# Row words by TensorE transposes, score weights first, and words behind their values in a graph attention kernel

### What is the reference?

```python
h = (x @ W.T + b).reshape(N, H, DH).transpose(1, 0, 2)     # N 6144, H 8, DH 64
a = einsum('hnd,hdk->hnk', h, aw)
scores = leaky_relu(a[:, :, 0][:, :, None] + a[:, :, 1][:, None, :], 0.2)
p = softmax(where(adj > 0, scores, -1e9), axis=2)
out = einsum('hij,hjd->hid', where(adj > 0, p, 0), h)
x = layernorm(x + out.transpose(1, 0, 2).reshape(N, H * DH))
```

### What was edited?

- Row words: for every head TensorE transposes them from `s_word` into `s_ps` (for head 1 at step 30, for later heads at tile 8 of the head before); `place_words` of ScalarE is gone. The load of `s_sb` for head 1 is issued after raw tile 24 rather than after all loads; later ones no longer wait for a placing.
- Front: the weights of the scores are loaded (in four parts) and multiplied first, no projection stands before them, and 16 projections stand among the scores, two after tile 2 and then one after every third tile.
- Values: the packs of row and column words stand before the first scaling; the 16 early values are scaled in steps 4 to 19, one each, beside the late one; attention of head 0 runs from step 6 (43 tiles by the last step, words 5 ahead) rather than from step 4 (45 tiles, 6 ahead).
- Masks: 14 more of the 48 are made by VectorE. Raw slots: 7 rather than 4, which leaves 8 word slots at first, and the rest from word 41.
- The groups in which the denominators are split, and the waits that guard the mask and word slots, are set anew to match. The score weights now take each quarter of `w_n` as it lands.
- End: moments of the first seven heads after the last word, VectorE adds the sums of the last head straight from PSUM, and the last head has 17 rather than 18 words by way of ScalarE and GpSimd.

```diff
--- before.py
+++ after.py
@@ -19,23 +19,21 @@
 PER_BANK = RT // BANKS
 SC = 2 * HEADS
 XS = 8
-RAW = 4
+RAW = 7
 RING = 15
 SIXTEEN = (2, 5, 8, 11, 14, 16, 19, 22, 25, 28, 31, 33, 36, 39, 42, 45)
 SEVENTEEN = (2, 4, 7, 10, 13, 16, 18, 21, 24, 27, 30, 32, 35, 38, 41, 44, 46)
...
 FOURTEEN = (3, 7, 11, 15, 19, 22, 25, 28, 31, 34, 37, 40, 43, 46)
-POOL_TILES = (FOURTEEN, SIXTEEN, SEVENTEEN, SIXTEEN, SEVENTEEN, SIXTEEN, SEVENTEEN, EIGHTEEN)
+POOL_TILES = (FOURTEEN, SIXTEEN, SEVENTEEN, SIXTEEN, SEVENTEEN, SIXTEEN, SEVENTEEN, SEVENTEEN)
 DVE_TILES = tuple(tuple(k for k in range(TILES) if k not in tiles) for tiles in POOL_TILES)
-FIRST = 3
-PROJECTS_AT = tuple(k for k in range(FIRST, 46) if k % 7 in (3, 6))
-EARLY = FIRST + len(PROJECTS_AT)
+PROJECTS_AT = (2,) + tuple(range(2, 46, 3))
+EARLY = len(PROJECTS_AT)
 LATE = TILES - EARLY
...
-EARLY_STEPS = tuple(LEADING + 27 * i // EARLY for i in range(EARLY))
+EARLY_STEPS = tuple(LEADING + i for i in range(EARLY))
 VALUES_OF = tuple((EARLY + j,) + tuple(i for i in range(EARLY) if EARLY_STEPS[i] == j) for j in range(LATE))
 VALUES_AT = tuple(i for step in VALUES_OF for i in step)
 PLACE_OF = tuple(VALUES_AT.index(k) for k in range(TILES))
@@ -53,43 +51,31 @@
 BANK_OF = tuple(bank_of(k) for k in range(TILES))
 DVE_REST_EVERY = 4
-TAKES_FIRST, TAKES_AFTER = 11, 5
+TAKES_AFTER = 4
 YS = 4
-DVE_MASKS = 6
-ATTENDS_FROM, ATTENDS_UNTIL = 4, 45
-WORDS_AHEAD = 6
+MASKS_FIRST = 6
+MASKS_OF_DVE = tuple(range(MASKS_FIRST)) + tuple(range(8, TILES, 3))
+ATTENDS_FROM, ATTENDS_UNTIL = 6, 43
+WORDS_AHEAD = 5
 EDGE = 9
-PLACE_FIRST_AT = 30
-S_WORDS_AT = 3
+SPREAD_FIRST_AT = 30
+S_WORDS_AT = 0
+ROWS_STORED_AT, WORDS_LOADED_AT = 20, 24
 SPREAD_AT = 2
...
 OWN_AFTER = (28, 30, 43, 45, 47, 47)
 BIASED_AT = (20, 21, 27, 28, 30, 31)
 OWN_SLOTS = 2
-PLACE_AT = 34
-WARMING = 16
+NEXT_SPREAD_AT = 8
+WARMING = 10
+X_FIRST = 3
 TAKE_AT = 12
...
 OUT_AT = 29
-EARLY_MOMENTS_AT = 41
 NORMED_BY_ACT = (2, 1)
 PS_S = 4
...
-    return min(TILES, DVE_MASKS + 7 * j // 4)
+    return min(TILES, MASKS_FIRST + 7 * j // 4)
 def dens_for(m):
...
@@ -319,6 +311,13 @@
                 if i >= RAW:
                     wait_mask(sp, i - RAW)
                 sp.dma_start(raw[:, i % RAW, :], adj_tiles[VALUES_AT[i]]).then_inc(raw_loaded[i % RAW], 16)
+            def load_words(h):
+                if h >= 2:
+                    sp.wait_ge(excess_set, words_before(POOL_TILES, h - 1) + 1)
+                sp.dma_start(s_sb[:, h % 2, :], t["s_rows"][h * RT:(h + 1) * RT, :].rearrange("t i -> (t i)").unsqueeze(0)
+                             .broadcast_to([P, ROWS])).then_inc(s_loaded, 16)
             def store_own(k):
                 sp.wait_ge(biased, k + 1)
@@ -333,37 +332,29 @@
                     sp.wait_ge(own_stored, 16 * (k // OWN_SLOTS * OWN_SLOTS))
                 sp.dma_start(own_rows(k), t["x"][k * P:(k + 1) * P, :]).then_inc(own_loaded[k % OWN_SLOTS], 16)
-            load_x(0)
+            sp.dma_start(small[:, :], t["small"]).then_inc(small_loaded, 16)
+            for b in range(FB):
+                sp.dma_start(w_n[:, b, :], t["w_n"][b * P:(b + 1) * P, :]).then_inc(wn_loaded[b], 16)
+            for i in range(X_FIRST):
+                load_x(i)
             for kb in range(KB):
                 sp.dma_start(w_t[:, kb, :], t["w_t"][kb * P:(kb + 1) * P, :]).then_inc(wt_loaded[kb], 16)
-            sp.dma_start(small[:, :], t["small"]).then_inc(small_loaded, 16)
-            for i in range(1, FIRST):
-                load_x(i)
-            sp.dma_start(w_n, t["w_n"].rearrange("(b f) k -> f b k", f=P)).then_inc(wn_loaded, 16)
-            for i in range(FIRST, XS):
+            for i in range(X_FIRST, XS):
                 load_x(i)
...
                 load_raw(i)
+                if i == ROWS_STORED_AT:
+                    sp.wait_ge(rows_out, 1)
+                    sp.dma_start(t["s_rows"], s_rows[:, :]).then_inc(rows_stored, 16)
+                if i == WORDS_LOADED_AT:
+                    sp.wait_ge(rows_stored, 16)
+                    load_words(1)
                 for k in range(RT):
                     if OWN_AFTER[k] == i:
                         load_own(k)
...
             sp.wait_ge(projected, TILES)
...
@@ -426,24 +417,27 @@
                                                 start=kb == 0 and x_part + w_part == 0, stop=kb == KB - 1 and x_part == 1)
                 last.then_inc(projected, 1)
-            def spread_words():
+            def spread_words(h):
+                if h == 1:
+                    pe.wait_ge(scaled, PLACE_OF[max(k for k in range(TILES) if BANK_OF[k] >= PS_H)] + 1)
+                if h >= 2:
+                    pe.wait_ge(dve_words, words_before(DVE_TILES, h - 1))
                 for k in range(RT):
-                    last = nc.tensor.transpose(s_ps[0][:, k * P:(k + 1) * P], s_word[:, k:k + 1].broadcast_to([P, P]), ident[:, :])
+                    last = nc.tensor.transpose(s_ps[h % 2][:, k * P:(k + 1) * P], s_word[:, h * RT + k:h * RT + k + 1].broadcast_to([P, P]),
+                                               ident[:, :])
                 last.then_inc(s_spread, 1)
-                nc.tensor.transpose(ps_rows, s_word[:, :], ident[:, :]).then_inc(rows_turned, 1)
+                if h == 0:
+                    nc.tensor.transpose(ps_rows, s_word[:, :], ident[:, :]).then_inc(rows_turned, 1)
...
                 nc.tensor.matmul(s_ps[0][:, 0:4 * P], warm[:, 0:P], warm[:, :], start=True, stop=True)
-            for i in range(FIRST):
-                project_tile(i)
             make_score_weights()
             pe.wait_ge(wa_split, 2)
-            i = FIRST
+            i = 0
             for k in range(TILES):
                 score_tile(k)
-                if k in PROJECTS_AT:
+                for _ in range(PROJECTS_AT.count(k)):
                     project_tile(i)
                     i += 1
@@ -491,7 +485,9 @@
                     find_tops()
                 if j == SPREAD_AT:
                     pe.wait_ge(words_packed, 1)
-                    spread_words()
+                    spread_words(0)
+                if j == SPREAD_FIRST_AT:
+                    spread_words(1)
                 if j == ATTENDS_FROM:
                     pe.wait_ge(scaled, LEADING)
                 for m in range(attended, attended_by(j)):
@@ -506,6 +502,8 @@
                     pe.wait_ge(sums_out, h - 1)
                 edge = EDGE if h == HEADS - 1 else 0
                 for m in range(TILES - edge):
+                    if m == NEXT_SPREAD_AT and h + 1 < HEADS:
+                        spread_words(h + 1)
                     attend(h, m)
                 for b in range(BANKS if edge else 0):
                     for m in range(TILES - edge, TILES):
...
@@ -574,20 +565,23 @@
                         act.wait_ge(den_set, 1)
                         nc.scalar.activation(every_value[:, first:end, :, DH], den_g[:, first:end, :], ACT.Copy).then_inc(dens_led, 1)
...
+            for i in range(X_FIRST):
+                lead_x(i)
             for kb in range(KB):
...
             taken = 0
-            for i in range(1, TILES):
+            for i in range(X_FIRST, TILES):
                 lead_x(i)
-                if taken < EARLY and i >= (TAKES_FIRST + taken if taken < FIRST else min(PROJECTS_AT[taken - FIRST] + TAKES_AFTER, TILES - 1)):
+                if taken < EARLY and i >= min(PROJECTS_AT[taken] + TAKES_AFTER, TILES - 1):
                     take_h(taken)
                     taken += 1
+            for i in range(taken, EARLY):
+                take_h(i)
             act.wait_ge(step_set, 2)
             nc.scalar.activation(spare_act[:, :], eps[:, :], ACT.Exp)
             act.wait_ge(args_set, 1)
@@ -595,20 +589,19 @@
             act.wait_ge(args_set, 2)
             nc.scalar.activation(g[:, :, :].rearrange("p t h -> p (t h)"), r_arg[:, :], ACT.Exp, scale=ALPHA).then_inc(exps_set, 1)
             nc.scalar.activation(r_expo[:, :], r_arg[:, :], ACT.Exp, scale=1.0 - ALPHA).then_inc(exps_set, 1)
-            masks, seen = DVE_MASKS, 0
+            masks, seen = MASKS_FIRST, 0
             for j in range(LATE):
+                if j == S_WORDS_AT:
+                    take_words()
                 for m in values_of_step(j):
                     lead_values(m)
-                if j == S_WORDS_AT:
-                    take_words()
                 for i in range(masks, masks_by(j)):
-                    make_mask(i)
+                    if i not in MASKS_OF_DVE:
+                        make_mask(i)
                 masks = masks_by(j)
...
                     act.wait_ge(s_placed, 1)
-                if j == PLACE_FIRST_AT:
-                    place_words(1)
                 for m in range(seen, words_by(j)):
                     if m in POOL_TILES[0]:
                         excess(0, m)
@@ -619,11 +612,9 @@
                     excess(0, k)
                     lift(0, k)
             for h in range(1, HEADS):
-                act.wait_ge(s_placed, h + 1)
```

(131 more changed lines are left out.)

### Where does the old version spend its time?

How to read it: one execution, slowest core, us unless ns; L and a number is a source line. 1 busy time by engine, 2 the same in 40 slices (tenths; PEclk the granted TensorE clock), 3 DMA queues, 4 the chain that set the end, 5 groups by cost and what they waited for, 6 DMA issues and landing times.

```text
span 439.7 us, 12967 instructions; the slowest of 8 cores (430.4 to 439.7 us)
## 1 busy us (share of the span) xinstructions
PE 369.5 (84%) x5633; PEld 282.4 (64%) x5633; DVE 343.1 (78%) x473; ACT 342.5 (78%) x473; POOL 327.1 (74%) x276
## 2 busy tenths in 40 slices
PE   6899989887777877979878998988989889798781
PEld 2555554344444444545668988988889889797771
DVE  2478988885546157327699999999999999999864
ACT  3545673578596478744799999999999999999943
POOL 2555983346475367466789999999999998999961
PEclk9969999989999799869999999999999989999988
DMA  7958987566566255601510101001001000000003
GB/s 187 307 154 202 244 226 233 146 212 187 173 169 203 78 176 158 190 0 51 156 63 3 39 3 28 14 3 37 3 3 40 1 39 4 1 3 3 1 1 144
DMA packets 19176, 42.70 MB, mean 97 GB/s; under 512 B 2176, under 2 KB 2224, under 8 KB 19120
## 3 DMA queue, kind: packets, MB, share of 16 engines
q1 hardware_dynamic: 19120, 41.88, 32.8%
HBM read 39.23 MB, written 2.65 MB: 95 GB/s over the span
## 4 chain that ended last, share of the span: by engine, by line
PE 30%; POOL 30%; ACT 20%; DVE 8%; DMA 5%; issue 5%; SPq 1%; POOLq 0%; DVEq 0%
POOL word L888 20%; PE acc L425 10%; PE acc L475 9%; ACT word L531 7%; ACT word L537 6%; PE s_ps L425 5%; PE acc L477 5%; DVE word L711 3%; DMA x_in<-x_t_dram 3%; POOL place L898 3%; POOL place L893 3%; ACT mask L521 3%; ACT place L571 2%; DVE y L692 2%; POOL res L923 1%
## 5 line engine op out<-in xcount | busy, mean ns | idle before, releaser
L475 PE MATMUL acc<-place,word 128*128 128x130 f16 x2304 | 215.6, 223 | 51.8 <-POOL word L888 26.3
L475 PEld LDWEIGHTS acc<-place,word 128*128 128x128 bf16 x2304 | 205.0, 99 | 63.3 <-POOL word L888 31.9
L711 DVE SCALAR_TENSOR_TENSOR word<-s_ps,r_word,mask 128x768 f32<-128x768 f32 x253 | 236.9, 1002 | 3.1 <-ACT s_sb L542 2.8
L888 POOL TENSOR_TENSOR word<-word,mask 128x768 f32<-128x768 f32 x131 | 202.3, 1573 | 28.5 <-ACT word L537 26.6
L477 PE MATMUL acc<-place,word 128*128 128x65 f16 x2304 | 213.4, 194 | 0.0
L477 PEld LDWEIGHTS acc<-place,word 128*128 128x128 f16 x2304 | 204.3, 99 | 2.6
L531 ACT ACTIVATE word<-s_sb,neg_r_word 128x768 f32<-128x768 f32 x131 | 121.9, 936 | 0.9 <-PE acc L477 0.9
L537 ACT ACTIVATE word<-word,r_word 128x768 f32<-128x768 f32 x131 | 121.9, 937 | 0.5
L425 PE MATMUL acc<-w_parts,place 128*128 128x512 f16 x432 | 104.1, 393 | 5.0 <-DVE w_parts L717 2.2
L898 POOL TENSOR_TENSOR place<-y,place 128x512 f16<-128x512 f32 x48 | 55.3, 1163 | 44.4 <-ACT place L571 44.3
L425 PEld LDWEIGHTS acc<-w_parts,place 128*128 128x128 f16 x432 | 41.0, 101 | 53.5 <-issue 8.4
(11 more groups left out here) (95 smaller groups left out, 180.6 us busy)
## 6 DMA issues: line engine op xcount, KB each, us to landing
raw<-adj_t_dram SPq DMA_DIRECT2D x48, 384.0 KB, 3.9
x_in<-x_t_dram SPq DMA_DIRECT2D x48, 256.0 KB, 5.3
s_sb<-s_rows_dram SPq DMA_DIRECT2D x7, 384.0 KB, 3.8
res<-x_dram SPq DMA_DIRECT2D x6, 256.0 KB, 4.2
out_dram<-res SPq DMA_DIRECT2D x6, 256.0 KB, 2.2
place<-w_t_dram SPq DMA_DIRECT2D x4, 256.0 KB, 6.9
place<-w_n_dram SPq DMA_DIRECT2D x1, 1024.0 KB, 11.4
x_biased_dram<-res SPq DMA_DIRECT2D x4, 256.0 KB, 2.6
```

The source lines that it names most:

```text
L475: nc.tensor.matmul(out, hi[:, i * P:(i + 1) * P], v, start=m == 0 and place == 0, stop=False, skip_group_check=True)
L711: nc.vector.scalar_tensor_tensor(out=word[:, slot_of(n), :], in0=s_ps[h % 2][:, 0:ROWS], scalar=r_word[:, k, h:h + 1], in1=mask[:, k, :], ...
L888: nc.gpsimd.tensor_tensor(tile, tile, mask[:, tile_at(h, m), :], ALU.mult).then_inc(pool_words, 1)
```

### How long did it take before?

| | |
|---|---|
| time, median of 3 runs | 442.07 us (438.0 to 442.83) |
| the profiled execution | 441.71 us, span 439.7 us on its slowest core |
| TensorE, busy in the span | 369.5 us (84%) |
| VectorE | 343.1 us (78%) |
| ScalarE | 342.5 us (78%) |
| GpSimd | 327.1 us (74%) |
| chain that ended last | PE 30%, POOL 30%, ACT 20%, DVE 8%, DMA 5%, issue 5% |

### Faster or slower?

Faster: a run takes 7.6% less time than it did.

407.3 us (406.52 to 409.72) against 441.6 us: the ratio is 0.9245, interval 0.9177 to 0.9313. The profiled execution has a span of 407.9 us on its slowest core.

A forecast was written before the change was run, and what follows sets the result against it. The prediction took TensorE to bound the front, its 99 us to be the values stage's floor, and VectorE to be full in the heads. It summed 442 - 3.5 - 13 - 3 - 1 = 421.5, say 422 us, range 410 to 437.

The forecast's parts named there:

- 13 us for the values stage: Values stage: scaling two values a step and attending later removes TensorE's waits for residual values; 13 us net gain.
- cut off at 205 us: Values stage, 32 projections with head 0: taken to last until about 205 us, with seven heads following.
- TensorE's 21.8 us of waiting: Values stage: TensorE's waits for GpSimd's residual values should go, with the order of work giving part back.
- TensorE's 99 us were the floor of the stage: Values stage: TensorE, busy 99 of 125 us, was taken as the floor of its length.
- 3 us were subtracted for the packs: Values stage: the two packs, now ahead of the first scaling, were to cost some 3 us.
- The masks: Values stage: 14 masks leave ScalarE (12.9 us) for about 0.55 us each on VectorE, which idles there.
- The seam: Between values stage and heads: row words loaded ahead free about 3 us, the ring of words covering some already.
- The heads: Seven heads: VectorE full, 40.00 of 40 us; ScalarE's lost placings give nothing, and six more transposes fit TensorE's idle time.
- The front: Scores and first projections: with score weights first, the front ends near 69 us; about 3.5 us gained.
- The end: Last head: one GpSimd word fewer and the moments moved behind it; about 1 us gained.
- The strongest way to the other side: Values stage: VectorE becomes the pace, taking 10 us more; front gains nothing, seam 3; ends at 449 us.

### Why was the prediction wrong in size and right in direction?

It said 422 us, 410 to 437. The kernel took 407.3.

**The main cause of the gain is the distance between values and words.** Counting from the two schedules, attention used to run 3 to 5 tiles behind the scaled values through nearly the whole stage of 32 steps; now it runs 8 to 13 behind for most of it, and 5 at the end. Put alone into the kernel before, that distance gave 411.6 us against 440.5, that is 29 of the 33 to 34 us; taken alone out of the kernel after, it gave 443.2 us. Attention alone begun later in the kernel before, which leaves a distance of 7 or 8 tiles, gave 413.9 us in a single execution. The mechanism is a loop across in-order engines: projection, scaling, lead, two masks, two passes of a word on ScalarE, GpSimd's product, GpSimd's rest, attention, next projection, 12.2 to 15.6 us in one turn of the chain. With 4 or 5 tiles of distance, and 1.6 tiles attended in a step, a turn had to fit into about three steps, and TensorE's own work is 3.6 us a step, 11 us in three. With the distance the chain in the middle of the stage is TensorE alone.

**The term that was mis-sized: 13 us for the values stage.** From the first to the last lead the stage went from 136.3 to 102.6 us in the mean of the 8 cores, 33.7 us shorter; from the end of the front to the last scaling it is 25.1 us shorter on the profiled cores. The direction and the mechanism of this term (attention waits less for values that were just made) held; its size did not. Three things in its working were off:

- The stage was cut off at 205 us. Its last scaling was at 214.6 us on that core, with three projections after 204. Most of what was taken for a seam between stages was the stage's own end.
- TensorE's 21.8 us of waiting for values that GpSimd had just finished were marked down for the order of work and not up for the clock. Before, TensorE was busy 116.9 us of 143.4 at a granted clock of 0.93; after, 112.5 of 118.3 at 0.99. So 20.6 us of the 25.1 gained on these cores are idle time and 4.5 are busy time. In the chain a projection right behind a gap took 4.12, 3.83 or 4.56 us where others take 2.6. Before the last of them TensorE was busy 2.85 of 5 us, and then the granted clock was 0.50 (before, core 5):

```profile
185.00:190.00 5.00, 2.85 (x18) 1.18 (x15) 4.10 (x6) 5.00 (x10) 3.99 (x3) 0.99 0.00 0
190.00:195.00 5.00, 4.28 (x30) 2.86 (x31) 0.12 (x1) 1.64 (x2) 4.22 (x6) 0.50 0.00 0
```

The Trainium skill, TensorE: Matmul & The Clock Gate, section "What's actually happening", says that the array is granted 1.2 GHz after idling and 2.4 GHz when busy; the rows agree, with this window at 0.50 before and 0.99 over the stage after. That TensorE's 99 us were the floor of the stage was for that reason wrong too: busy time shrinks when the gaps go.

- 3 us were subtracted for the packs ahead of the first scaling. The first lead did come 3.2 us later (80.0 against 76.8), yet the stage ended 30 us earlier. What the packs' place costs by itself no run shows.

**The masks.** Moving 14 from ScalarE (12.9 us) was given part of the credit. With them back on ScalarE the kernel took 406.9 us, the same. ScalarE's busy time is 81 of 118 us; work taken from an engine with slack gave nothing with the loop open. It gave no gain in the closed loop either: with the masks on VectorE and only the distance taken back, the kernel took 443.2 us.

**The raw slots** were left out of the sum, since the masks of before waited only 1.4 us for their loads. With four slots the kernel after took 411.9 us, and masks on VectorE waited 11.0 us. In the kernel before with the distance alone, which has four slots, ScalarE's masks waited 7.4 us where they had waited 1.4. A stage that runs some 30 us faster asks for the same adjacency in less time, and a buffer that was deep enough no longer is.

**The seam (3 us forecast).** From the last scaling to the sums of head 0 it took 7.9 us before and 9.0 after, and with the late row words and ScalarE's placing restored the kernel took 408.5 us, 1.2 more, which is within the noise. So the late load cost nearly nothing; that the ring of words covered it is my reading of it.

**The heads**, where nothing was forecast, gained 3.0 us: from GpSimd's addition of head 0 to that of head 6 the eight cores took 174.4 us on average before and 171.4 after. With the late load and the placing restored they took 173.1, so 1.7 us belong to the row words; no run separates the other 1.3. That VectorE is full (40.00 of 40 us busy, before and after) did not mean that nothing could be gained: it ran 45 instructions in that time before and 46 after. Why, no run shows.

**The front (3.5 us forecast)** ended 2.6 us earlier on the profiled cores: TensorE's last projection there ended at 68.6 and not 71.2. The gain isn't seen further on, since the first lead came 3.2 us later. The kernel before with the distance alone, its front, packs, masks and slots untouched, copied the sums of head 0 at 189.7 us in the mean of the cores, the kernel after at 190.9. So up to there all the other parts of the change together brought nothing; what the kernel after has over it lies mostly in the heads.

**The end (1 us forecast)** is 0.9 us shorter on the profiled cores; in the mean of the eight it is the same, 35.0 us from GpSimd's addition of head 6 on.

The strongest way to the other side, VectorE as the pace of the stage through masks and packs, didn't come: VectorE is busy 100 of 118 us there and has slack left.

### What carries over to other kernels?

When several in-order engines pass work in a ring, count in tiles how far the consumer runs behind the producer, and the time of one turn. The turn divided by the distance, in steps, should be below the busiest engine's work in a step. By the figures here, as an estimate: 12.2 to 15.6 us over some 3 steps is 4 to 5 us, above TensorE's 3.6, and over 5 to 8 steps it is about 3 us or less. Where it isn't below, first change the order, not the load of an engine; and forecast a TensorE stage that loses its gaps from its busy time at full clock, and from where its last instruction stands in the trace. Then look again at the buffers that were deep enough for the slow stage.

### What was not expected of the hardware?

VectorE's mask takes 545 to 551 ns before, where all six are made while GpSimd has little to do (busy 2.3 of 13 us), but in the kernel after 547 to 1907, median 781, and a scaling that reads SBUF (`y<-place`) has a median of 1079 ns against 683 before, where the form that reads PSUM stays at 673 to 693 ns. GpSimd is busy 86 of 118 us in that stage after, 80 of 143 before. With the distance taken back out of the kernel after, and so the same 20 masks on VectorE, GpSimd is busy 84 of 152 us and the medians are 552 and 682 ns. The Trainium skill, SBUF — State Buffer, section "Summary: rules for kernel authors", says that when VectorE runs in its two-port mode, or has two SBUF inputs while GpSimd reads SBUF, the second of the two to issue waits until the first has finished. The scaling's durations agree, with two SBUF inputs beside GpSimd's rests; in which mode the mask runs, with one input, no run shows. The masks from 88 us on cost VectorE 1.1 us each in the mean (14.7 us for 13), not the 0.55 that the prediction took:

```profile
L684 DVE TENSOR_SCALAR mask<-raw x20: 547/781/1907, 75.0 to 164.2; 128x768 fp8e4<-128x768 int32 x20
```
```profile
L679 DVE TENSOR_TENSOR y<-place,scaled_g x16: 676/1079/1768, 89.7 to 146.2; 128x512 f32<-128x512 f32 x16
```
